# Expert lists padded from tiles of their own, all orders and bank choices new, routed tiles in rounds of 34 and 37, and an early class of rows from four batches

**Profiler page.** How to read it: one execution, slowest core, us unless ns; L and a number is a source line. 1 busy time by engine, 2 the same in 40 slices (tenths; PEclk the granted TensorE clock), 3 DMA queues, 4 the chain that set the end, 5 groups by cost and what they waited for, 6 DMA issues and landing times.

```text
span 1851.6 us, 46100 instructions
## 1 busy us (share of the span) xinstructions
PE 1709.0 (92%) x17630; PEld 994.1 (54%) x17630; DVE 1532.0 (83%) x2761; ACT 1077.3 (58%) x1346; POOL 960.7 (52%) x1131
## 2 busy tenths in 40 slices
PE   5678889999999999999999999999999999899986
PEld 2233435545555455545454545454545878678664
DVE  7898999888988998898889888988885777556777
ACT  2568767666767676667667766767576332223221
POOL 2234356466545655555655556546466467445433
PEclk8689999999999999999999999999999999899998
DMA  4245321313131312122112212122123767767997
GB/s 148 54 134 154 86 58 49 70 38 105 29 82 28 96 43 65 31 88 53 54 48 71 53 54 65 53 60 65 53 66 104 179 137 159 167 139 158 286 302 275
DMA packets 214133, 183.14 MB, mean 99 GB/s; under 512 B 146640, under 2 KB 182232, under 8 KB 212128
## 3 DMA queue, kind: packets, MB, share of 16 engines
q1 hardware_dynamic: 200768, 143.87, 30.9%
q0 software_dynamic: 12960, 36.06, 6.0%
q10 hardware_dynamic: 192, 0.26, 0.1%
HBM read 65.23 MB, written 62.19 MB: 69 GB/s over the span
## 4 chain that ended last, share of the span: by engine, by line
PE 54%; DVE 14%; POOL 7%; DMA 5%; issue 5%; SPq 5%; ACT 4%; ACTq 0%; DVEq 0%; POOLq 0%
PE pair L1889 11%; PE pair L1897 11%; PE pair L1941 6%; PE pair L1867 6%; PE pair L1843 5%; DVE max_part L1329 5%; PE pair L1921 4%; POOL lists L992 3%; PE pair L1817 3%; PE pair L1932 2%; PE pair L1829 2%; PE pair L1967 2%; ACT arena L1139 2%; SPq L721 1%; ACT feat L1089 1%
## 5 line engine op out<-in xcount | busy, mean ns | idle before, releaser
L1139 ACT ACTIVATE arena<-pair 128x1024 f32<-128x1024 f32 (+1 forms) x640 | 572.5, 939 | 209.2 <-PE pair L1867 184.8
L1329 DVE TENSOR_REDUCE max_part<-pair 128x2 f32<-128x1024 f32 (+2 forms) x448 | 532.4, 1211 | 65.0 <-PE pair L1843 61.9
L1897 PE MATMUL pair<-feat_parts,ffn_sb 128*128 128x512 f16 x1536 | 377.3, 381 | 7.4 <-DVE arena L1551 4.2
L1889 PE MATMUL pair<-arena,v_sb 128*32 128x256 f32 (+1 forms) x5120 | 322.6, 373 | 3.3 <-DVE max_part L1329 1.2
L1843 PE MATMUL pair<-arena 48*128 48x128 f16 (+3 forms) x2304 | 204.2, 283 | 37.3 <-DVE max_part L1329 10.8
L1867 PE MATMUL pair<-arena 50*128 50x256 f16 (+1 forms) x2560 | 208.6, 265 | 29.9 <-DVE max_part L1329 12.7
L922 POOL TENSOR_SCALAR_AFFINE_SELECT arena<-arena 128x1024 f32<-128x1024 f32 x128 | 140.5, 1098 | 181.9 <-ACT arena L1121 181.9
L916 POOL TENSOR_SCALAR_AFFINE_SELECT arena<-arena 128x512 f32<-128x512 f32 x256 | 162.4, 648 | 136.5 <-ACT arena L1139 135.5
L1007 POOL DMA_INDIRECT slots<-arena,feat x142 | 142.9, 1006 | 157.4 <-DVE arena L1563 126.6
L1897 PEld LDWEIGHTS pair<-feat_parts,ffn_sb 128*128 128x128 f16 x1536 | 131.3, 98 | 173.6 <-issue 27.5
L1921 PE MATMUL pair<-parts,arena 128*128 128x256 f16 x1704 | 200.9, 277 | 12.2 <-DMA parts<-lists 8.8
(11 more groups left out here) (218 smaller groups left out, 2158.3 us busy)
## 6 DMA issues: line engine op xcount, KB each, us to landing
arena<-parts SPq DMA_DIRECT2D x380, 64.0 KB, 2.3
rows<-x SPq DMA_DIRECT2D x8, 1024.0 KB, 5.6
x_sb<-x SPq DMA_DIRECT2D x16, 512.0 KB, 4.7
base<-norm SPq DMA_DIRECT2D x14, 512.0 KB, 2.9
ffn_parts<-hidden SPq DMA_DIRECT2D x8, 768.0 KB, 4.1
arena<-ffn_parts SPq DMA_DIRECT2D x8, 768.0 KB, 6.4
x_sb<-ffn_w SPq DMA_DIRECT2D x6, 768.0 KB, 5.6
norm<-ffn_w SPq DMA_DIRECT2D x6, 768.0 KB, 7.4
```

Source lines behind the costliest of these rows:

```text
L1139: sc.activation(to[:, :, lo:QC], of[:, :, lo:QC], ACT.Exp, scale=SCALE / QK_SCALE ** 2).then_inc(exp_done, 1)
L1329: return vec.tensor_reduce(to, of, AX.X, ALU.max)
L1889: last = mm(to[32 * j:32 * j + 32, lo:QC], v_sb[:, kt, h:h + 32], probs[:, u % RING, at + lo:at + QC], start=(kt == 0), stop=(kt == 2 * c ...
L1897: last = mm(to[:, 0:512], w_up[s][W_PART[i]][:, f, m * RH + h * P:m * RH + (h + 1) * P], feat_parts[:, A_PART[i], f, c * 512:(c + 1) * 512 ...
```

**Starting point.**

| what | value |
|---|---|
| median of 3 runs | 1859.01 us (1856.49 to 1861.08) |
| the profiled execution's own time | 1853.3 us |
| its span in the trace | 1851.6 us |
| TensorE (PE) busy | 1709.0 us, 92% |
| VectorE (DVE) busy | 1532.0 us, 83% |
| ScalarE (ACT) busy | 1077.3 us, 58% |
| GpSimd (POOL) busy | 960.7 us, 52% |
| chain that ended last | PE 54%, DVE 14%, POOL 7%, DMA 5%, issue 5%, SP queue 5%, ACT 4% |

**Computes.**

```python
h = _layernorm(x, axis=-1) * (1 + ca) + sa
x = x + ga * _L0_attn_ref(h, L0_attn_w_qkv, L0_attn_w_o)
h = _layernorm(x, axis=-1) * (1 + cb) + sb
x = x + gb * _L0_ffn_ref(h, ...)
...
shared = jax.nn.silu(xf @ shared_w1.T) * (xf @ shared_w2.T) @ shared_w3.T
scores = jax.nn.sigmoid(xf @ router_w.T)
_, top_idx = jax.lax.top_k(scores + expert_bias, TOP_K)
mask = jax.nn.one_hot(top_idx, N_EXPERTS, dtype=xf.dtype).sum(axis=-2)
gates = scores * mask
h12 = jnp.einsum('td,ehd->teh', xf, w12)
h1, h2 = jnp.split(h12, 2, axis=-1)
h = jax.nn.silu(h1) * h2 * gates[:, :, None]
routed = jnp.einsum('teh,edh->td', h, w3)
return (shared + routed).reshape(b, s, d)
```

**Modification.** Six things change together.

- The tiles fall into rounds of 34 and 37 instead of 41 and 30.
- The table of tiles has one class more in each round. The counts after four batches are kept (`carry_four`), and tiles whose rows come from the first four batches stand first. So the first outputs, those of four batches, wait for tile 41 instead of tile 54; the halves 8 to 11 wait for tile 54 at `out_load:8`.
- VectorE builds the table with more small operations: 24 columns of 37 tiles in the second round instead of 16 columns in a buffer for 41, and 16 columns in the first instead of 8.
- The pads come from two tiles of their own, filled at the start of the program. Before, the zeros were written into the row buffer by GpSimd after the last scatter (`make_pads`).
- The seven idle tiles are padded by two DMAs in the "second" body instead of by 14 DMAs at the end; the lists' open ends keep their 16 DMAs.
- All five orders and all bank strings are new. Of these, only the parts of "end" around the boundary of the rounds and the output are shown here.

```diff
--- before.py
+++ after.py
@@ -81,9 +81,14 @@
 LIST_ROWS = IDLE + IDLE_TILES * ROWS
 PADS = NE + IDLE_TILES
 FULL_TILES = -((NE * (ROWS - 1) - ROUND[0] * T * TOPK) // ROWS)
-TILES = (FULL_TILES, ALL_TILES - FULL_TILES)
+FIRST_TILES = 34
+TILES = (FIRST_TILES, ALL_TILES - FIRST_TILES)
+assert FIRST_TILES <= FULL_TILES
 
 SIX_DONE = (ROUND[0] * T * TOPK + NE * (ROWS - 1)) // ROWS
+FOUR = 4
+FOUR_DONE = max((FOUR * T * TOPK + NE * (ROWS - 1)) // ROWS, FIRST_TILES + NE)
+assert FOUR_DONE <= SIX_DONE
 SCORE_AT, ID_AT = 2 * D, 2 * D + 2 * NE
 FIRST_AT = ID_AT + 2
 RW = FIRST_AT + 2
@@ -127,179 +132,180 @@
...
-        scatter:15 xr:26 tup:25 ty:23 xr:27 tlo:25 tup:26 tlo:26 close:0 pads ty:24 xr:28 tup:27 table_rest:1:0 tlo:27 ty:25 xr:29 tup:28 ty:26 xr:30 tup:29
-        tlo:28 tlo:29 ty:27 xr:31 tup:30 ty:28 ty:29 tlo:30 xr:32 xr:33 tup:31 tup:32 ty:30 tlo:31 tlo:32 close:1 xr:34 tup:33 up:1:0 up:1:1 tlo:33 hid:0
-        close:2 up:1:2 up:1:3 up:1:4 ty:31 up:1:5 up:2:0 up:2:1 hid:1 up:2:2 table_rest:1:1 ty:32 xr:35 xr:36 tup:34 tup:35 up:2:3 up:2:4 tlo:34 tlo:35 up:2:5
-        ty:33 close:3 ty:34 ty:35 xr:37 tup:36 xr:38 tup:37 tlo:36 tlo:37 up:3:0 up:3:1 xr:39 tup:38 up:3:2 tlo:38 up:3:3 ty:36 xr:40 hid:2 ty:37 xr:41 tup:39
...
-        xr:58 tup:56 tlo:55 tlo:56 out_load:0 tup:57 ty:55 xr:59 ty:56 xr:60 tlo:57 tup:58 tlo:58 tup:59 out_load:1 out_make:0 up:4:0 up:4:1 up:4:2 out_load:2
-        ty:57 xr:61 tup:60 ty:58 xr:62 tlo:59 up:4:3 up:4:4 up:4:5 out_make:1 up:5:0 up:5:1 up:5:2 tup:61 up:5:3 up:5:4 up:5:5 up:6:0 up:6:1 hid:4 hid:5
-        out_load:3 out_store:0 out_store:1 ty:59 tlo:60 up:6:2 up:6:3 hid:6 up:6:4 up:6:5 xr:63 out_load:4 up:7:0 up:7:1 out_make:2 tup:62 up:7:2 up:7:3
...
-        xr:66 down:0:2 down:1:0 down:1:1 tlo:64 tup:65 ty:63 xr:67 tlo:65 down:1:2 out_load:6 out_load:7 ty:64 out_make:4 out_make:5 xr:68 tup:66 tup:67
-        out_store:4 tlo:66 tlo:67 up:8:0 out_load:8 out_store:5 out_load:9 out_make:6 up:8:1 up:8:2 ty:65 out_store:6 xr:69 up:8:3 up:8:4 ty:66 ty:67 up:8:5
-        out_make:7 up:9:0 out_store:7 up:9:1 up:9:2 tup:68 tlo:68 xr:70 tup:69 out_make:8 down:2:0 down:2:1 ty:68 tlo:69 up:9:3 up:9:4 up:9:5 up:10:0 tup:70
-        out_make:9 down:2:2 down:3:0 tlo:70 up:10:1 out_load:10 out_load:11 hid:8 hid:9 up:10:2 out_store:8 out_store:9 down:3:1 down:3:2 up:10:3 up:10:4
...
+        ty:19 count:1 xr:22 tup:21 xr:23 tup:22 scatter:12 tlo:21 ty:20 xr:24 tup:23 close:0 ty:21 scatter:13 xr:25 tlo:22 tlo:23 tup:24 ty:22 xr:26 tlo:24
+        tup:25 tlo:25 ty:23 xr:27 tup:26 ty:24 xr:28 tup:27 tlo:26 ty:25 xr:29 tup:28 up:1:0 tlo:27 tlo:28 table:1 table_rest:1:0 ty:26 up:1:1 up:1:2 close:1
+        close:2 up:1:3 up:1:4 scatter:14 scatter:15 xr:30 tup:29 ty:27 xr:31 tup:30 close:3 up:1:5 up:2:0 tlo:29 up:2:1 up:2:2 ty:28 xr:32 table_rest:1:1
+        tlo:30 tup:31 ty:29 xr:33 tlo:31 tup:32 ty:30 xr:34 tup:33 tlo:32 tlo:33 ty:31 xr:35 tup:34 ty:32 xr:36 tup:35 ty:33 gate_rows tlo:34 xr:37 tup:36
+        up:2:3 up:2:4 tlo:35 tlo:36 hid:1 ty:34 xr:38 tup:37 up:2:5 ty:35 xr:39 tup:38 tlo:37 tlo:38 ty:36 xr:40 hid:2 tup:39 ty:37 xr:41 tlo:39 tup:40 ty:38
+        xr:42 tlo:40 ty:39 xr:43 tup:41 tlo:41 ty:40 xr:44 tup:42 ty:41 xr:45 tup:43 tlo:42 tlo:43 tup:44 out_load:0 ty:42 xr:46 tlo:44 ty:43 out_load:1 xr:47
+        tup:45 out_make:0 tlo:45 up:3:0 up:3:1 up:3:2 ty:44 xr:48 out_load:2 tup:46 tup:47 tlo:46 out_make:1 ty:45 xr:49 tlo:47 ty:46 tup:48 xr:50 out_load:3
+        tup:49 tlo:48 ty:47 xr:51 tlo:49 tup:50 ty:48 xr:52 tup:51 up:3:3 up:3:4 up:3:5 out_make:2 tlo:50 out_store:0 out_load:4 ty:49 xr:53 up:4:0 up:4:1
...
+        out_load:11 down:1:0 out_make:9 down:1:1 tlo:66 ty:64 xr:68 ty:65 tup:67 xr:69 tup:68 down:1:2 tlo:67 tlo:68 down:2:0 down:2:1 down:2:2 out_make:10
+        up:9:3 up:9:4 up:9:5 up:10:0 hid:8 hid:9 out_store:9 first_loads up:10:1 up:10:2 out_make:11 ty:66 down:3:0 down:3:1 down:3:2 xr:70 ty:67 tup:69
+        tup:70 tlo:69 ty:68 up:10:3 up:10:4 tlo:70 up:10:5 up:11:0 up:11:1 up:11:2 out_store:10 out_store:11 ty:69 ty:70 up:11:3 up:11:4 up:11:5 up:12:0
...
@@ -462,7 +470,6 @@
         row_ids = rows16[:, :, ID_AT:FIRST_AT].bitcast(F32)
         row_first = rows16[:, :, FIRST_AT:RW].bitcast(F32)
         rows32 = rows16[:, :, :].rearrange("p t n -> p (t n)").bitcast(F32).rearrange("p (t n) -> p t n", t=NT)
-        pad_rows = rows32[:, 0:RT, :]
 
         wqk_in = flat[:, 3072:4096].rearrange("p (g f n) -> p g f n", g=NG, f=NF)
         wv_in = flat[:, 1024:1024 + NF * D].rearrange("p (f n) -> p f n", f=NF)
@@ -505,7 +512,7 @@
         small = in_feat1[:, 2 * RT * KNOWN + 2 * ROWS:1024]
 
         table_tmp = [in_feat1[:, 2 * RT * KNOWN:512], small[:, 144:]]
-        table_past = [in_feat1[:, 512:1024], v_sb[:, :, :].rearrange("p t n -> p (t n)")]
+        table_past = [in_feat1[:, 1024:2048], v_sb[:, :, :].rearrange("p t n -> p (t n)")]
         tile_sel = [small[:, c * RT * NE:(c + 1) * RT * NE].rearrange("p (t e) -> p t e", e=NE) for c in range(2)]
         tile_gate = [small[:, 64 + c * RT:64 + (c + 1) * RT] for c in range(4)]
         tile_id = [small[:, 128 + c * RT:128 + (c + 1) * RT].bitcast(U32) for c in range(8)]
@@ -557,6 +564,7 @@
         feat_in = [sem(f"feat_in{h}") for h in range(2)]
         router_full, score_ready, chosen_ready = sem("router_full"), sem("score_ready"), sem("chosen_ready")
         rank_full, slots_ready, carried, count_full, count_read = (sem(n) for n in ("rank_full", "slots_ready", "carried", "count_full", "count_read"))
+        four_kept = sem("four_kept")
         listed_done = sem("listed_done")
         up_half, up_full, silu_ready, half_mixed, hidden_ready = (sem(n) for n in ("up_half", "up_full", "silu_ready", "half_mixed", "hidden_ready"))
         hidden_high, hidden_low = sem("hidden_high"), sem("hidden_low")
@@ -634,7 +642,7 @@
         SHIFTED = 16 * 2
         TURNED = 16 * 4
         O_SPLIT = NQ
-        PADS_OUT = 16 * 2 * PADS
+        PADS_OUT = 16 * 2 * (NE + 1)
         LISTED = 16 * TOPK * NT // 2
 
         def buffer_of(v, use):
@@ -699,9 +707,9 @@
                     sp.wait_ge(values_done, at_unit(B - 1, SLOTS - RING + used))
                 sp.dma_start(experts[:, e, :], ffn_parts[e]).then_inc(experts_in, 16)
 
-            def pad(row, k):
-                sp.dma_start(list_rows(row)[:, :, 0:ID_AT // 2], pad_rows[:, :, 0:ID_AT // 2]).then_inc(pads_out, 16)
-                sp.dma_start(list_rows(row)[:, :, ID_AT // 2:], pad_known[:, k, :, :]).then_inc(pads_out, 16)
+            def pad(to, first, n):
+                sp.dma_start(to[:, :, 0:ID_AT // 2], pad_zero[:, :].unsqueeze(1).to_broadcast([P, n, ID_AT // 2])).then_inc(pads_out, 16)
+                sp.dma_start(to[:, :, ID_AT // 2:], pad_known[:, first:first + n, :]).then_inc(pads_out, 16)
 
             def load_tile(i):
                 r, n = ORDER[i]
@@ -807,13 +815,10 @@
                     elif kind == "close":
 
                         q = at[0]
-                        sp.wait_ge(pads_made, 3)
                         sp.wait_ge(tails_ready, 1)
                         for e in range(2 * q, 2 * q + 2):
                             row = sp.value_load(tails[0:1, e:e + 1], min_val=e * LIST, max_val=(e + 1) * LIST - ROWS)
-                            pad(row, e)
-                        for k in range(2 * q, min(2 * q + 2, IDLE_TILES)):
-                            pad(IDLE + k * ROWS, NE + k)
+                            pad(list_rows(row), e * RT, RT)
                     elif kind == "first_tiles":
                         sp.wait_ge(table_ready, 1)
                         sp.wait_ge(listed_done, at_half(B - 2, 1) * LISTED)
@@ -825,8 +830,9 @@
                     elif kind == "gate_rows":
                         gate_rows()
                     elif kind == "out_load":
-                        if at[0] == 0:
-                            for i in range(SIX_DONE - 4, SIX_DONE):
+                        if at[0] in (0, 2 * FOUR):
+                            done = SIX_DONE if at[0] else FOUR_DONE
+                            for i in range(done - 4, done):
                                 sums_of(sp, i)
                         load_base(at[0])
@@ -857,6 +863,9 @@
                         if tail:
                             sp.wait_ge(x_scaled, at_half(f, 1))
                         load_gates(b)
+                        if v == "second":
+                            sp.wait_ge(pads_made, 3)
+                            pad(list_dram[IDLE:LIST_ROWS, :].rearrange("(t p) d -> p t d", p=P), NE * RT, IDLE_TILES * RT)
 
             sp.dma_start(ct_sb, c_t).then_inc(c_in, 16)
             load_x1(0)
@@ -907,6 +916,10 @@
             gp.affine_select(ident[:, :], ident[:, :], [[-1, P]], ALU.not_equal, 1.0, 0, 1).then_inc(pool_set, 1)
             pool.wait_ge(pool_set, 12 + 2 * NE)
             gp.tensor_copy(ident_b[:, :], ident[:, :]).then_inc(pool_set, 1)
+            gp.memset(pad_zero[:, :], 0.0).then_inc(pads_made, 1)
```

(76 more changed lines are left out.)

283 lines of the change are left out of this document (139 added, 144 removed).

**Predicted.** TensorE was taken to bound the kernel, with idle room at its start and end. 12 us gained at the end, 2 us lost to the table and 1 us gained elsewhere made 11 us, to 1848 us, range 1830 to 1866 us.

**Effect.** New time over old: 0.9863, so faster.

| kernel | median | range |
|---|---|---|
| before | 1857.75 us (4 runs) | 1854.63 to 1861.08 us |
| after | 1831.88 us (4 runs) | 1829.24 to 1836.34 us |

The ratio is 0.9863, with a 95% interval of 0.9833 to 0.9893: 25.9 us faster by the medians. The profiled execution took 1829.24 us, with a span of 1827.4 us, 24.2 us less than the span before.

A forecast was written before the change was run, and what follows sets the result against it.

The forecast's parts named there:

- at the end: Behind 1700 us: outputs started from tile 41 on remove half of TensorE's 27.2 us idle time, 10 to 13 us gained.
- the pads: At the boundary of the rounds: early pads in fewer DMAs, but a sooner boundary; plus or minus 4 us, counted as nothing.
- the start: Start of the kernel, 31.6 of 200 us idle: a new order may gain or lose some 3 us.
- the loop: Steady loop, TensorE busy 389.78 of 400 us: new orders and banks gain 0 to 4 us over the whole loop.
- the table: Bodies last and end: some 17 more small VectorE operations in each, mostly hidden, 2 us lost.
- The new orders ahead of the tiles: Start and steady loop: little left to win; the sum counts 1 us gained elsewhere than at the end.
- The slower side: Rounds' boundary: last scatter lands after 34 tiles, the 7.9 us wait doubles or triples, 1866 us; slower by over 0.3%: 0.17.

**Why the prediction was right, and where it was not.**

The forecast was 1848 us, 1830 to 1866 us, from 1859 us; measured were 1831.88 us against 1857.75 us. The direction held, and the range by 1.9 us. The gain was 25.9 us and not 11 us. That the range held is in part luck: with every term at its best (13 us at the end, 4 us for the pads, 3 us in the start, 4 us in the loop, nothing lost to the table) the forecast's sum reaches 1835 us, so its lower bound stood on none of its terms.

**The main cause.** The outputs of the first four batches start early, in an order of the tiles' stage that is built around them. The profiled execution gained 24.2 us, of which 18.0 us came behind the first tile. Only the two together gain. With both the ratio to before is 0.9863. With the output steps put back to their late places, and all else new, the kernel took 1855.67 us, a ratio of 0.9994. With the early outputs in TensorE's old order and banks it took 1859.34 us, a ratio of 1.0028. Both of these had the new pads and the new orders ahead of the tiles, which alone gave 0.9965 and 0.9974, so half of the pair costs more than nothing. What this shows is the worth of the pair. It does not show what starting 68 us earlier (first load of sums at 1646.8 instead of 1715.2 us) is worth by itself, since no order was made anew for late outputs: steps moved by only seven tiles cost more than steps moved by thirteen. Which feature of the new order does it is open too: moving the last batch's shared-network steps beside the outputs brought only 1856.97 us, and the fine order and the banks were not tried apart.

**Early outputs halve the idle time at the end.** The forecast took 10 to 13 us from the 27.2 us that TensorE idled behind 1700 us. They fell to 13.7 us, so this term was nearly right in size. Its reason was not: it said that the DMA engines had room earlier, as if the crowd at a DMA share of 0.99 were the trouble. There was room (the share between tiles 33 and 54 rose from 0.76 to 0.98), but the share from 1700 to 1800 us is still 0.96, and TensorE idles only 2.0 us between tiles 54 and 70. With late outputs, three quarters of their bytes taken away lowered the share there from 0.94 to 0.50 and brought back only about 4 us of 24 us; three quarters of VectorE's work on them brought about 5 us. Places in the queues can cost more: with the outputs seven tiles later VectorE stood 5.63 us before a sum whose load had not landed and TensorE waited 9.2 us, later 4.78 us and 8.9 us, and the kernel took 1860.89 us, a ratio of 1.0047. That the late outputs lose their 24 us in the same way was not shown.

**The new orders ahead of the tiles, taken as 1 us.** This term was mis-sized most. They gave 6.2 us in the profiled execution (about 5 us over all kernels that share them): 4.4 us up to the first list scatter of batch 0, and about 2 us in the steady loop, for which 0 to 4 us had been allowed. Put back alone, these four bodies made the kernel after take 1841.99 us (0.9929), and put alone into the kernel before they made it 1851.95 us (0.9974, about 5 us).

**The pads, counted as nothing.** The forecast put TensorE's wait of 7.9 us down to the second round's first tile. That reading was wrong: that tile's load was issued at 1633.9 us, while the wait ended at 1583.8 us. The DMA queue had stood 6.8 us at a pad whose zeros waited for the last scatter, with unrelated tile loads behind it. Pads of their own tiles, alone, brought the kernel before to 1847.84 us, a ratio of 0.9965. In the whole change this gain does not show: TensorE idled 11.1 us between tiles 0 and 33 before and 10.9 us after.

**The table, counted as 2 us and mostly hidden.** It was not hidden: its last part held VectorE for 5.3 us, right after VectorE had stood 3.56 us for a tile's rows, and TensorE waited 4.4 us for the tile operation behind it. That took the place of the pads' wait. So 2 us lost for pads and table together was not far off (the stretch from tile 0 to tile 33 took 157.0 us before and 156.4 us after), but by two errors of opposite sign. With the last part of the table one step earlier and its running sum in doubling steps the kernel took 1823.75 us, 0.9840 of before; against 0.9863 for the kernel after this is likely a gain and not shown beyond doubt.

**The slower side.** The fear was that 34 tiles would end before the last scatter landed, and the wait at the boundary of the rounds would double. The last scatter did come later, at 1582.9 instead of 1567.1 us, but tile 34 was loaded at 1593.5 us, and TensorE's longest wait for a tile's load in the whole stage is 1.6 us. Rounds of 41 and 30 in the version with outputs seven tiles later took 1861.54 us against 1860.89 us with 34 and 37, so there the split does nothing; it lets the outputs begin early.

**Why more than the sum.** The 24.2 us of the profiled execution against the forecast's 11 us, term by term: 6.2 against 1 us ahead of the tiles; 14.6 us of idle time gone behind tile 54 against 12 us; 0.8 us of idle time gone ahead of tile 54 against 2 us lost; and 2.5 us less busy time for the same work (348.65 to 346.12 us), against nothing. Altogether idle time behind the first tile fell by 15.5 us, from 42.5 to 27.0 us. With the waits went stretches at the lower of TensorE's two clocks: its granted share rose from 0.95 to 0.98 in the first part of the stage, from 0.98 to 1.00 in the second and from 0.97 to 1.00 in the third; behind tile 70 it fell from 0.91 to 0.85.

**What to carry to other kernels.**

A wait in a queue that is served in order falls on whatever stands behind it: find what the queue itself stood at before blaming the transfer that came late. Moving work early in such a schedule pays only if loads keep their lead over their users and the steps around them are ordered anew; here either half alone gained nothing, and a shift by seven tiles cost more than the whole gain. And price small-operation chains by their count, not by their data.
